# Rearranging the last of 32 groups in a graph-attention and layer-norm kernel

## The diff under test

Only the tail is touched: SyncE's transfers of the last two groups and every engine's last iteration. Group 31 gets its own small layer-norm tiles; its x is loaded during group 30's iteration, in one transfer, into x_blocks, the tile that held x for turning. Group 31's aggregates go to two banks of gram_ps and two of the ring, and the parts of its K lie in t_hi and t_lo. On GpSimd, group 30's edges are scaled ahead of the norms' roots, and s is scaled ahead of group 29's layer-norm factors. GpSimd's scaling of the last edges goes to ScalarE, in four pieces, and the scaling of the other half and the sum become one VectorE operation per graph; the degrees are summed in two halves. VectorE makes K of group 30 and its low part ahead of the low parts of the values. TensorE turns group 31's K ahead of group 30's aggregates. Of group 31's squares, ScalarE makes two and VectorE two, and VectorE normalises all four graphs. y of groups 30 and 31 is stored two graphs at a time, in turns. The definitions of the new tiles and semaphores are cut.

```diff
+        x_last = x_blocks[:].rearrange("p (b c) d -> p b (c d)", b=GB)
...
+        kt_last_hi, kt_last_lo = (t[:, 0, :2].rearrange("p b a n -> p (b a) n") for t in (t_hi, t_lo))
...
+        last_banks = [gram_flat[:, 0:D], gram_flat[:, D:2 * D], ring[0][:], ring[1][:]]
...
+                if g is LAST - 1:
+                    sp.wait_ge(xt_turned, GB * NG)
+                    sp.dma_start(x_last, x[LAST * GB:].rearrange("b n d -> n b d")).then_inc(x_last_loaded, 16)
...
+            for b in range(0, GB, 2):
+                sp.wait_ge(normed, GB * (LAST - 1) + b + 2)
+                sp.dma_start(y[(LAST - 1) * GB + b:(LAST - 1) * GB + b + 2].rearrange("b n d -> n b d"),
+                             x_nodes[0][:, b:b + 2]).then_inc(y_stored[b], 16)
+                sp.wait_ge(normed_last, b + 2)
+                sp.dma_start(y[LAST * GB + b:LAST * GB + b + 2].rearrange("b n d -> n b d"),
+                             x_last[:, b:b + 2]).then_inc(y_stored[b + 1], 16)
             for b in range(GB):
-                sp.wait_ge(y_stored[b], 16 * (LAST - 1))
-                sp.dma_start(x_nodes[1][:, b], x[LAST * GB + b]).then_inc(x_loaded[1][b], 16)
-            store(LAST - 1, 0, group(y, LAST - 1))
-            for b in range(GB):
-                if b == 0:
-                    sp.wait_ge(normed, GB * LAST + 1)
-                else:
-                    sp.wait_ge(normed_last, b)
-                sp.dma_start(y[LAST * GB + b], x_nodes[1][:, b]).then_inc(y_stored[b], 16)
-            for b in range(GB):
-                sp.wait_ge(y_stored[b], 16 * NG)
+                sp.wait_ge(y_stored[b], 16 * (NG - 1))
...
-            def aggregates(g, parity, last=False):
+            def aggregates_last(g, parity):
                 pe.wait_ge(kt_hi_made, g + 1)
                 pe.wait_ge(kt_lo_made, g + 1)
                 for b in range(GB):
-                    if last:
-                        pe.wait_ge(resid_made, GB * (g - 1) + b + 1)
-                    elif g is LAST - 1:
+                    if b >= 2:
+                        pe.wait_ge(resid_made, GB * (g - 1) + b - 1)
+                    product(last_banks[b], [(kt_last_hi[:, b], v_hi[parity][:, b]), (kt_last_hi[:, b], v_lo[parity][:, b]),
+                                            (kt_last_lo[:, b], v_hi[parity][:, b])]).then_inc(o_last_made, 1)
+            def aggregates(g, parity):
+                pe.wait_ge(kt_hi_made, g + 1)
+                pe.wait_ge(kt_lo_made, g + 1)
+                for b in range(GB):
+                    if g is LAST - 1:
                         pe.wait_ge(v_lo_made, GB * LAST + b + 1)
                     else:
                         pe.wait_ge(t_lo_made, NT * (g + DEPTH) + RING + b + 1)
                     aggregate(g, parity, b)
-            def iteration(g, parity, before=2, last=False):
+            def iteration(g, parity, before=2):
                 if before:
                     pe.wait_ge(s_made, g)
...
                     elif b == 0:
                         pe.wait_ge(wvo_lo_made, C)
                     value(g, parity, b)
-                    if b == 0 and last:
-                        pe.wait_ge(pl_copied, 2)
-                        turn(p_l, turn_ps, turned_p)
-                    if b == 1 and last:
-                        pe.wait_ge(q_made, g + 1)
-                        turn(q_g, turq_ps, turned_q)
-                if last:
-                    pe.wait_ge(s_scaled_made, g + 1)
-                    pe.wait_ge(s_made, g + 1)
-                    turn(s_scaled, turn_ps, turned_p)
-                else:
-                    projects(g + 1, 1 - parity)
+                projects(g + 1, 1 - parity)
                 if before:
                     aggregates(g - 1, 1 - parity)
-                if last:
-                    pe.wait_ge(kt_made, g + 1)
-                    pe.wait_ge(d_made, g + 1)
-                    turn(kt_whole, turq_ps, turned_q)
-                    aggregates(g, parity, last=True)
+            def last_iteration(g, parity):
+                pe.wait_ge(s_made, g)
+                pe.wait_ge(q_made, g)
+                grams(g, parity)
+                pe.wait_ge(resid_made, GB * (g - DEPTH) + 1)
+                value(g, parity, 0)
+                pe.wait_ge(pl_copied, 2)
+                turn(p_l, turn_ps, turned_p)
+                pe.wait_ge(resid_made, GB * (g - DEPTH) + 2)
+                value(g, parity, 1, chunks=range(2))
+                pe.wait_ge(q_made, g + 1)
+                turn(q_g, turq_ps, turned_q)
+                value(g, parity, 1, chunks=range(2, C))
+                pe.wait_ge(resid_made, GB * (g - DEPTH) + 3)
+                value(g, parity, 2, chunks=range(1))
+                pe.wait_ge(s_scaled_made, g + 1)
+                pe.wait_ge(s_made, g + 1)
+                turn(s_scaled, turn_ps, turned_p)
+                value(g, parity, 2, chunks=range(1, C))
+                pe.wait_ge(resid_made, GB * (g - DEPTH) + 4)
+                value(g, parity, 3)
+                pe.wait_ge(kt_made, g + 1)
+                pe.wait_ge(d_made, g + 1)
+                turn(kt_whole, turq_ps, turned_q)
+                aggregates(g - 1, 1 - parity)
+                aggregates_last(g, parity)
             for g in range(HEAD):
                 iteration(g, g % 2, before=min(g, 2))
             with pe.Fori(HEAD // 2, HEAD // 2 + ROUNDS) as i:
                 iteration(2 * i, 0)
                 iteration(2 * i + 1, 1)
-            for g in range(NG - TAIL, NG):
-                iteration(g, g % 2, last=g == LAST)
+            for g in range(NG - TAIL, LAST):
+                iteration(g, g % 2)
+            last_iteration(LAST, LAST % 2)
...
+            def scale_last(g, b):
+                act.wait_ge(coef_made, g + 1)
+                nc.scalar.activation(edges[:, 1, b], edges[:, 1, b], ACT.Identity, scale=coef_last[:, 1, b:b + 1])\
+                    .then_inc(scaled_g_made, 1)
+            def centre_last(b):
+                act.wait_ge(mean_last_made, b + 1)
+                act.wait_ge(centred, GB * LAST + b - 1)
+                nc.scalar.activation(unread[b % 2], x_last[:, b], ACT.Square, bias=last_mean[:, b:b + 1],
+                                     accum_out=last_square[:, b:b + 1]).then_inc(centred_last, 1)
             def last_iteration(g, parity):
                 centre(g - DEPTH, parity, 0)
                 centre(g - DEPTH, parity, 1)
...
                 centre(g - DEPTH, parity, 3)
                 copy_pl(g, 1)
                 split_v(g, parity, 0)
+                split_k(g - 1)
+                exp_g(g)
                 split_v(g, parity, 1)
-                exp_g(g)
                 split_v(g, parity, 2)
+                for b in range(GB):
+                    scale_last(g, b)
+                normalise(g - DEPTH, parity, 0)
                 split_v(g, parity, 3)
-                split_k(g - 1)
-                for b in range(GB):
+                split_k(g, last=True)
+                for b in range(1, GB):
                     normalise(g - DEPTH, parity, b)
-                split_k(g, last=True)
                 for b in range(GB):
                     centre(g - 1, 1 - parity, b)
-                for b in range(GB):
-                    centre(g, parity, b)
+                for b in range(2):
+                    centre_last(b)
                 for b in range(GB):
                     normalise(g - 1, 1 - parity, b)
-                normalise(g, parity, 0)
...
-            def scale_last(g):
+            def degree_last(g, a):
+                if a:
+                    dve.wait_ge(edges_g_made, g + 1)
+                else:
+                    dve.wait_ge(edges_l_made, g + 1)
+                nc.vector.tensor_reduce(degree[:, a], edges[:, a], AX_X, ALU.add)\
+                    .then_inc(degree_g_made if a else degree_made, 1)
+            def sum_k_last(g):
                 dve.wait_ge(coef_made, g + 1)
-                nc.vector.tensor_tensor(edges[:, 0], edges[:, 0], over_nodes(coef_last[:, 0]), ALU.mult)\
-                    .then_inc(scaled_l_made, 1)
-            def sum_k_last(g):
-                dve.wait_ge(scaled_l_made, 1)
-                dve.wait_ge(scaled_made, 2 * g + 1)
-                nc.vector.tensor_tensor(kt_whole[:], edges[:, 0], edges[:, 1], ALU.add).then_inc(kt_made, 1)
+                for b in range(GB):
+                    dve.wait_ge(scaled_g_made, b + 1)
+                    last = nc.vector.scalar_tensor_tensor(out=kt_whole[:, b], in0=edges[:, 0, b],
+                                                          scalar=coef_last[:, 0, b:b + 1], in1=edges[:, 1, b],
+                                                          op0=ALU.mult, op1=ALU.add)
+                last.then_inc(kt_made, 1)
             def split_k(g, last=False):
                 dve.wait_ge(kt_hi_made, g + 1)
-                lo_of(kt_lo[:], turq_ps[:] if last else kt_whole[:], kt_hi[:]).then_inc(kt_lo_made, 1)
```

(149 more changed lines are left out.)

## The computation

```python
def layer(h, causal_mask, W_lang, W_grav, W_V, W_O, gate_logit, log_sigma):
    z_l, z_g, v = (einsum('bnd,ed->bne', h, W) for W in (W_lang, W_grav, W_V))
    zn  = z_l / maximum(norm(z_l, axis=-1, keepdims=True), EPS)
    A_l = maximum(einsum('bnd,bmd->bnm', zn, zn), 0) * not_eye
    sq  = sum(z_g * z_g, axis=-1, keepdims=True)
    d2  = maximum(sq + swapaxes(sq, -1, -2) - 2 * einsum('bnd,bmd->bnm', z_g, z_g), 0)
    A_g = exp(-d2 / (2 * exp(log_sigma) ** 2)) * not_eye
    K_l, K_g = (A * causal_mask / maximum((A * causal_mask).sum(-1, keepdims=True), EPS) for A in (A_l, A_g))
    w   = sigmoid(gate_logit)
    return einsum('bnd,ed->bne', einsum('bnm,bmd->bnd', w * K_l + (1 - w) * K_g, v), W_O)

y = layernorm(x + layer(x, adj, ...))      # (a - mean) / sqrt(var + 1e-5)
```

## Where the time went without the edit

| what | us |
|---|---|
| time, median of 3 runs | 1124.64 (1122.36 to 1124.86) |
| the profiled execution's own time | 1122.95 |
| span of its trace | 1121.2 |
| PE (TensorE matmul) busy in the span | 1093.7 (98%) |
| DVE (VectorE) busy | 887.6 (79%) |
| ACT (ScalarE) busy | 528.3 (47%) |
| POOL (GpSimd) busy | 515.7 (46%) |

### Its profile

One profiled execution on the slowest core, in us unless ns is written; L12 is line 12 of the kernel. 1 busy time (PEld: TensorE's weight loads), 2 busy tenths in 40 slices (PEclk: granted clock), 3 DMA queues, 4 the chain that ended last, 5 costly groups with the idle time before them and its releaser, 6 DMA issues.

```text
span 1121.2 us, 20351 instructions
## 1 busy us (share of the span) xinstructions
PE 1093.7 (98%) x5569; PEld 937.4 (84%) x5569; DVE 887.6 (79%) x1784; ACT 528.3 (47%) x996; POOL 515.7 (46%) x1047
## 2 busy tenths in 40 slices
PE   9999999999999999999999999999999999999992
PEld 8878888888888888888888888888888888888871
DVE  5577878888878888887888887888888888888764
ACT  5332445554444555444455444455544445554443
POOL 2123554454554445455444545544545544453531
PEclk9999999999999999999999999999999999999996
DMA  9242345554554554465455445455545545553433
GB/s 252 51 136 72 104 127 161 157 166 120 162 160 134 164 159 153 120 176 145 145 163 155 149 132 178 129 159 154 166 125 157 159 136 164 159 151 106 140 113 131
DMA packets 165662, 162.43 MB, mean 145 GB/s; under 512 B 17536, under 2 KB 114944, under 8 KB 165632
## 3 DMA queue, kind: packets, MB, share of 16 engines
q1 hardware_dynamic: 165632, 162.06, 49.4%
HBM read 112.00 MB, written 50.00 MB: 144 GB/s over the span
## 4 chain that ended last, share of the span: by engine, by line
PE 95%; DVE 1%; POOL 1%; issue 1%; ACT 1%; DVEq 0%; POOLq 0%; ACTq 0%
PE ring L364 46%; PE ring L383 10%; PE ring L384 10%; PE ring L385 10%; PE gram_ps L396 5%; PE gram_ps L398 5%; PE gram_ps L397 5%; PE ring L446 1%; PE gram_ps L364 0%; PE turn_ps L438 0%; PE turn_ps L364 0%; ACT wo_raw L627 0%; POOL wl_raw L1147 0%; DVE v_lo L710 0%; ACT s_l L643 0%
## 5 line engine op out<-in xcount | busy, mean ns | idle before, releaser
L1158 POOL TENSOR_TENSOR xt_lo<-xt_whole,xt_hi 128x512 fp32r<-128x512 f32 x128 | 162.1, 1298 | 318.3 <-ACT xt_hi L548 318.3
L364 PE MATMUL ring<-xt_hi,u_hi 128*128 128x512 f32 x640 | 249.0, 389 | 0.0
L364 PE MATMUL ring<-xt_lo,u_hi 128*128 128x512 f32 x640 | 249.0, 389 | 0.0
L364 PE MATMUL ring<-xt_hi,u_lo 128*128 128x512 f32 x640 | 249.0, 389 | 0.0
L710 DVE TENSOR_TENSOR t_lo<-ring,t_hi 128x512 fp32r<-128x512 f32 x256 | 170.5, 676 | 77.1 <-ACT t_hi L548 76.8
L548 ACT ACTIVATE t_hi<-ring 128x512 fp32r<-128x512 f32 x256 | 152.9, 597 | 166.5 <-PE ring L364 162.2
L548 ACT ACTIVATE v_hi<-ring 128x512 fp32r<-128x512 f32 x128 | 76.6, 598 | 311.0 <-PE ring L385 311.0
L383 PE MATMUL ring<-wvo_hi,xt_hi 128*128 128x512 f32 x512 | 199.8, 390 | 0.0
L384 PE MATMUL ring<-wvo_lo,xt_hi 128*128 128x512 f32 x512 | 199.6, 390 | 0.0
L385 PE MATMUL ring<-wvo_hi,xt_lo 128*128 128x512 f32 x512 | 199.2, 389 | 0.0
L396 PE MATMUL gram_ps<-t_hi,xt_hi 128*128 128x256 f32 x512 | 144.9, 283 | 1.5 <-DVE t_lo L710 1.5
(11 more groups left out here) (150 smaller groups left out, 1860.6 us busy)
## 6 DMA issues: line engine op xcount, KB each, us to landing
x_blocks<-in_x SPq DMA_DIRECT2D x256, 128.0 KB, 4.1
wo_raw<-in_x SPq DMA_DIRECT2D x64, 256.0 KB, 4.5
wv_raw<-in_x SPq DMA_DIRECT2D x64, 256.0 KB, 4.2
out_y<-wo_raw SPq DMA_DIRECT2D x64, 256.0 KB, 4.5
out_y<-wv_raw SPq DMA_DIRECT2D x64, 256.0 KB, 4.4
turn_dram<-block_turned SPq DMA_DIRECT2D x62, 256.0 KB, 2.1
whole_turned<-turn_dram SPq DMA_DIRECT2D x248, 64.0 KB, 2.0
wl_raw<-coef_dram SPq DMA_DIRECT2D x31, 512.0 KB, 4.3
```

The lines of the kernel that those rows point to most:

```text
L364: last = nc.tensor.matmul(out, lhsT, rhs, start=(n == 0), stop=(n == len(pairs) - 1))
L1158: nc.gpsimd.tensor_tensor(xt_lo[parity][:, :, b], xt_whole[b][:], xt_hi[parity][:, :, b].bitcast(F32), ALU.subtract).then_inc(xt_lo_made, 1)
```

## A guess before measuring

TensorE was taken as the bound up to the last slice, then a chain across engines in the last 45 us. Terms 6.8 + 2.7 - 1.1 = 8.4 us gave 1116.3 us, between 1112.8 and 1120.3.

## Timing with the edit

New time over old: 0.994, so faster.

The changed kernel took 1118.37 us (median of 7 runs, 1114.28 to 1119.63), beside 1122.36 us for the kernel before in the same comparison. The ratio is 0.994, with a 95% interval of 0.9922 to 0.9958: 4.7 to 8.8 us less. The medians alone differ by 4.0 us and the means by 5.8 us: of the changed kernel's runs three lie at 1114.3 to 1115.7 us and four at 1118.4 to 1119.6 us. The profiled execution took 1118.37 us, its span 1116.6 us.

What follows compares the result with a forecast made beforehand.

Steps and rivals of the forecast that it cites:

- 2.55 us of edge scaling and 4.1 us of layer-norm factors: GpSimd, last 45 us: scaling group 30's edges and making group 29's layer-norm factors leave the chain, 6.7 us less.
- 0.5 us back to VectorE's queue: VectorE, last stretch: its own queue (K of group 30, splits, edges, degrees) then binds and takes back 0.5 us.
- scaling the last edges in pieces on ScalarE: Last edges: four ScalarE pieces, each joined by one VectorE operation, replace GpSimd's scaling and two full-width operations; 0.6 us gained.
- the start of K's turn: TensorE, last group: K's turn should start 6.8 us earlier, near 1090.5 instead of 1097.27 us.
- 3.66 us wait for GpSimd's factors: VectorE, behind K's turn: its wait of 3.66 us for GpSimd's factors goes.
- group 30's residuals: VectorE: until now half done ahead of K's split, they come wholly behind it, costing 1.0 us.
- What the end gives back: End of the kernel: extra squares, normalising and stores, less a dropped ScalarE wait, subtract 1.1 us from the gain.
- Two squares on VectorE: Last layer norm: two squares made on VectorE cost about 0.5 us.
- the fourth normalised graph: Last normalising: VectorE handles four graphs instead of three, costing 0.5 us of the 1.46.
- the larger last stores: Very end: the larger last store costs about 1 us more, an estimate.
- the dropped wait for ScalarE: End of the kernel: the wait of 0.87 us for ScalarE goes.
- The way it could have ended slower: Last groups: early x load delays coefficient rows, VectorE stands until about 1087, TensorE slows; 1128 us, unlikely; slower 0.04.

## Review

### Why the prediction was right

The main cause of the measured gain is a shorter tail. From VectorE's last masking of the grams to the end of the span the kernel takes 35.73 us instead of 44.07 us, 8.34 us less; the forecast was a sum of 8.4 us and 1116.3 us, and 1118.37 us was measured, beside 1122.36 us for the kernel before (ratio 0.994, 0.9922 to 0.9958).

**K earlier.** The forecast took 2.55 us of edge scaling and 4.1 us of layer-norm factors off GpSimd's chain, gave 0.5 us back to VectorE's queue, counted 0.6 us for scaling the last edges in pieces on ScalarE, and put the start of K's turn 6.8 us earlier. It came 7.0 us earlier: 5.8 us up to the last edges where 6.2 were counted, 0.5 us from the degrees summed in halves, which was not counted, and 0.7 us from the pieces.

The size was right, the account of the kernel before was not. There VectorE took up the last edges at 1091.75 us without a wait, and TensorE had turned s by 1091.39 us: VectorE's own order came last, by 0.4 us, and not GpSimd's chain. Between the masking and the last edges VectorE had stood 1.90 and 1.89 us for high parts of the values and 1.32 us for that of group 30's K; in the changed kernel it stands 0.79 us there, and that makes 4.3 of the 5.8 us.

Two runs show that both orders have to change. GpSimd's new order alone, in the kernel before, shortened the tail by 0.94 us, and none of that is the 6.7 us: VectorE's order stayed, its low part of group 30's K took 0.69 us instead of 1.10 us, and TensorE's turn of K 0.66 us instead of 1.11 us. GpSimd's old order in the otherwise changed kernel made the tail 44.24 us, so that the whole gain was gone: VectorE waited 5.03 us for the scaled edges and TensorE 7.20 us for s. Each of the two is one run, but the tails of traces whose kernels differ only in tile addresses or in a wait at the start agree within 0.3 us (35.73, 35.98 and 35.91 us; 44.07 and 43.99 us). That the sum came out so near is in part luck: the 0.5 us given back to VectorE's queue was set and not worked out; it came out at 0.9 us, and the halved degrees, not counted, made up for it. The pieces on ScalarE, the halved degrees and TensorE's new order were not tried alone; their shares are read from the stretches.

**Own tiles for the last layer norm.** The forecast counted the 3.66 us wait for GpSimd's factors less 1.0 us for group 30's residuals, 2.7 us in all. The stretch from K's turn to group 31's first residual shrank by 2.9 us: group 30's means came 0.8 us later behind K's turn, and the stretch from them to the residual lost 3.75 us. With that wait alone put back into the changed kernel the tail grew by 4.0 us, to 39.77 us.

**What the end gives back.** Forecast 1.1 us, measured 1.6 us. Two squares on VectorE cost 0.76 us for 0.5, the fourth normalised graph 0.45 us for 0.5, the stretch from the last normalised graph to the end 1.23 us, for an estimated 1 that was put on the larger last stores; the dropped wait for ScalarE gave 0.84 us for 0.87. The second store of group 30's y, ready at 1109.06 us, was issued at 1110.94 us, behind the first of group 31, and the last store at 1111.45 us. How much of the 1.23 us is the size of the stores and how much their order, no run shows.

**The way it could have ended slower.** The forecast put it at 1128 us, without its terms: the early load of x delays group 30's coefficient rows, VectorE stands for K of group 30, and TensorE drops to its slower pace. GpSimd was done with those edges at 1079.45 us, 4.7 us before VectorE took them up at 1084.15 us, and TensorE was granted 1.00 up to the last product.

**What the forecast did not see.** It subtracted its 8.4 us from 1124.64 us, the median of three runs of the kernel before; over the seven beside the changed kernel its median is 1122.36 us. From there the tail's 8.3 us lead to 1114.0 us, which only the two fastest of seven runs reach, at 1114.28 us. The median lies 4.4 us above that, and that it still came within 2.1 us of the forecast is helped by the starting point, which was 2.3 us too high. The missing part lies at the start: the profiled execution, the one of 1118.37 us, was 3.7 us late before the tail began. W_grav landed 10.1 us after its issue instead of 7.2 us, TensorE stood 2.20 us and then ran at a granted clock of 0.50, so that 24 products took 6.69 us instead of 5.01 us. The change does not touch these loads, and two other variants with the changed kernel's tile addresses had landings of 7.9 and 9.8 us, with the tail beginning at 1077.06 and 1080.53 us. The kernel before spreads as well, from 1121.76 to 1126.28 us over its 33 runs. With one and the same added wait at the start, the kernel before took 1126.40 us and the changed one 1117.57 us: 8.8 us by the medians, 8.4 us by the means, good to about 2 us. So the times scatter by some 4 us in either kernel without any change, and with that wait no cost outside the tail of more than about 2 us is seen. What makes W_grav land early or late stays open: it landed after 6.6 and 8.4 us also where no load of x, W_O or W_V ran beside it. Whether late starts are more frequent in the changed kernel stays open too: the four traces with its tile addresses have landings of 7.9 to 10.1 us, the four with the old addresses 6.6 to 8.6 us, and with the new small tiles declared behind all others it took 1115.64 us (6 runs).

### What to carry to other kernels

When the chain of waits blames one engine, ask at the join which input was there last, and read "issue" in the chain as a queue that it does not show. Here the 6.7 us that the chain put on GpSimd gave 0.9 us when they were moved alone, and that through shorter operations; with a new order on the other engines they were worth 8.5 us. So count a reordering by walking every engine's queue in the new order up to the join. And where a start scatters by several us, read a change at the end from the stretch that it touches, between two events that both kernels have.

### What the runs showed of the hardware that was not expected

W_grav's load of 1 MB, issued at the same place of the program, landed between 6.6 and 10.1 us later in eight traces, and a landing near 10 us cost more than its own lateness because TensorE then ran for a while at the lower of its two levels (0.50 of full speed). The length of the stand alone does not decide it: in the kernel before with the added wait TensorE stood 2.45 us for W_O and was granted 1.00 in every stretch around it, where the changed kernel had dropped after 2.20 us.

GpSimd's operations on tiles of 128x4 take 0.20 us, but the one at 1084.21 us took 0.68 us and ended at 1084.89 us, just behind VectorE's addition of two SBUF tiles (1084.15 to 1084.83 us); before, VectorE's low part of K took 1.10 us instead of 0.69 us while GpSimd scaled s from 1089.64 to 1090.68 us. The Trainium skill, in "SBUF — State Buffer", section "Who interferes with whom", says that a VectorE instruction with two SBUF inputs contends with a GpSimd instruction that reads SBUF, and calls what they share an exclusive lock; the traces agree, with 0.68 us against 0.20 us and 1.10 us against 0.69 us. It is not free: before, the 0.4 us stood in VectorE's order directly ahead of the last edges. In the changed kernel VectorE's operation at 1088.25 us, which masks the other half of the edges ahead of them, took 0.84 us beside the end of the scaling of s, and 1.13 us in the run with the small tiles declared last, whose last edges came 0.25 us later into the tail (9.11 us instead of 8.86 us).
